# First slots scaled from the layer norm's variance and turned inside attention; seeded gate banks; POOL roots and blends; an unrolled slot loop

### Which function is being tuned?

```python
x = _layernorm(x + attention(x))                  # 16 heads of 64, causal
# second stage: slots = x, P = ctx
Pn = rmsnorm(P, input_norm_w)
k_proj = Pn @ Wk.T
v_proj = Pn @ Wv.T
for _ in range(3):
    sn = rmsnorm(slots, slot_norm_w)
    q_proj = sn @ Wq.T
    scores = einsum('bkd,bmd->bkm', q_proj, k_proj) * D ** -0.5
    attn = softmax(scores, axis=-2)               # over the slots k
    attn = attn / (sum(attn, axis=-1, keepdims=True) + 1e-6)
    updates = einsum('bkm,bmd->bkd', attn, v_proj)
    # GRU cell, h = slots
    r = sigmoid(xr + hr)                          # x* from updates @ wih.T + bih
    z = sigmoid(xz + hz)                          # h* from slots @ whh.T + bhh
    n = tanh(xn + r * hn)
    slots = (1.0 - z) * n + z * slots
x = _layernorm(x + slots)
x = _layernorm(x + moe(x))                        # 8 experts, top 2
```

### Which lines change?

The square sum of a layer-normed row follows from its variance v: its inverse root mean square times the norm's own factor is the inverse root of v(1 + 1e-6) + 1e-11. VectorE computes both inverse roots in one chain and writes the scaled slots before the normed rows; both are turned in attention's PSUM ring, each copied by one ScalarE instruction per quarter (snS, x1S). The slots of the first 8 blocks are no longer scaled or turned in the slot stage. TensorE's bias matmuls are replaced by one seeding of four banks and from block 2 on by a ScalarE copy of the bias into the pair of banks. POOL computes the blends of blocks 0 to 17 (a fourth operation makes z) and the inverse roots, by a power of -0.5, for two blocks at a time. The steps stand unrolled. In ScalarE's step the first tanh now stands ahead of the updates' copy, and the squares, one block later, ahead of the second tanh. The diff, cut to its core:

```diff
-        EXTRA_AFTER = {12: ("c3", "kq0"), 13: ("kq3",), 14: ("vp2",)}
+        EXTRA_AFTER = {12: ("c3", "kq0"), 13: ("kq3", "n0", "n1"), 14: ("vp2", "x0", "x1"), 15: ("n2", "x2")}
...
+        bias_all = carve(pool_k, 4 * D)
+        x1S = pool_k[:, 4096:4096 + N]
+        snS = pool_k[:, 4096 + N:4096 + 2 * N]
+        first_var = full_mask[:, 0:2 * T].rearrange("p (a t) -> p a t", a=2)
+        first_rs = full_mask[:, 2 * T:4 * T].rearrange("p (a t) -> p a t", a=2)
+        halves_neg = full_mask[:, 6 * T:6 * T + 4]
+        first_rt = full_mask[:, 4 * T:6 * T].rearrange("p (a t) -> p a t", a=2)
...
-        RING_BANKS = (0, 1, 6)
+        RING_BANKS = (0, 6, 1)
...
+        LATE = BLOCKS - B8 + 2
...
-                pool.wait_ge(h0_free, j + 1)
+                pool.wait_ge(h0_dve if j % 2 else h0_act, j // 2 + 1)
                 pool.tensor_copy(quarter(x1n, j), quarter(h, j)).then_inc(x1n_ready, 1)
+            def blend(n, b):
+                pool.wait_ge(new_ready, n + 1)
+                hb = h[:, 2 * b:2 * b + 2, :]
+                nb = new[:, b % 2, :, :]
+                pool.tensor_tensor(tmp3, hb, nb, ALU.subtract).then_inc(blend_link, 1)
+                pool.tensor_scalar(z_part, trz[:, b % 2, :, D:2 * D], 0.5, 0.5, ALU.mult, ALU.add).then_inc(blend_link, 1)
+                pool.wait_ge(blend_link, 3 * n + 2)
+                pool.tensor_tensor(tmp3, tmp3, z_part, ALU.mult).then_inc(blend_link, 1)
+                pool.wait_ge(blend_link, 3 * n + 3)
+                pool.tensor_tensor(hb, tmp3, nb, ALU.add).then_inc(h_ready, 1)
+                pool.wait_ge(h_ready, n + 1)
+            def inverse_root(n):
+                t0 = 2 * ((n - 1) % 8)
+                pool.wait_ge(sq_ready, n + 1)
+                pool.tensor_scalar(var[:, t0:t0 + 4], sq[:, t0:t0 + 4], RMS_EPS, None, ALU.add).then_inc(raised, 1)
+                pool.wait_ge(raised, n // 2 + 2)
+                pool.tensor_tensor(r_h[:, t0:t0 + 4], var[:, t0:t0 + 4], halves_neg, ALU.pow).then_inc(r_ready, 1)
+            pool.memset(halves_neg, -0.5).then_inc(raised, 1)
+            pool.wait_ge(x1n_ready, 4)
+            for n in range(LATE):
+                blend(n, n % 8)
+                if n % 2 == 0 and 2 <= n <= BLOCKS - B8:
+                    inverse_root(n - 1)
...
+            def turn_rows(name, rows, ready, q):
+                pe.wait_ge(ready, q + 1)
+                bank = claim(f"{name}{q}")
+                for k in range(4):
+                    last = pe.transpose(bank[:, k * P:(k + 1) * P], rows[:, 4 * q + k, :], ident[:, :])
+                last.then_inc(ring_full, 1)
...
+            def turn_s0(q):
+                turn_rows("n", h, s0_ready, q)
...
+                    turn_s0(0)
+                    turn_s0(1)
                 if n == 14:
                     context_values(2)
-            turn_x1(0)
-            turn_x1(1)
+                    turn_x1(0)
+                    turn_x1(1)
+                if n == 15:
+                    turn_s0(2)
+                    turn_x1(2)
             output(T - 1)
-            turn_x1(2)
-            stay_warm(6, 5)
-            for j in range(4):
-                if j == 2:
-                    turn_x1(3)
-                pe.wait_ge(x1T_free, 2 + 2 * (j // 2))
-                if j == 3:
-                    pe.wait_ge(o_free, T)
+            stay_warm(3, 16)
+            turn_s0(3)
+            turn_x1(3)
+            def turn_h0(j):
...
-            stay_warm(3, 20)
             def turn_slots(n, b):
-                pe.wait_ge(sn_ready, n + 1)
-                wait(pe, snh_ready, n)
+                pe.wait_ge(sn_ready, n - 7)
+                wait(pe, snh_ready, n - 8)
+                if n == 8:
+                    pe.wait_ge(h0_act, 1)
...
+                if n < 8:
+                    pe.wait_ge(ring_free, item["n3"] + 1)
+                    turned = snS[:, 256 * b:256 * b + 256]
+                else:
+                    pe.wait_ge(snh_ready, n - 7)
+                    turned = snh[:, b % 4, 0:256]
                 wait(pe, exB, n)
                 for m in range(2):
                     last = pe.matmul(ps[:, 1, m * 256:(m + 1) * 256], kq[:, (2 * b + m) * P:(2 * b + m + 1) * P],
-                                     snh[:, b % 4, 0:256], start=True, stop=True)
+                                     turned, start=True, stop=True)
...
+            def seed_banks(first):
+                for bank in (first, first + 1):
+                    last = pe.matmul(ps[:, bank, :], ones_b[:, :], bias[:, :], start=True, stop=True)
+                last.then_inc(bias_full, 1)
             def gates(n, b):
                 pe.wait_ge(updT_ready, n + 1)
-                wait(pe, npre_ready, n - 1)
+                if n < 2:
+                    pe.wait_ge(bias_kept, 1)
+                else:
+                    pe.wait_ge(seeded, n - 1)
                 for t in range(2):
                     bank = ps[:, 4 + 2 * (b % 2) + t, :]
-                    pe.matmul(bank, ones_b[:, :], bias[:, :], start=True, stop=False)
-                    pe.matmul(bank[:, 0:3 * D], updT[:, b % 2, t * P:(t + 1) * P], w_ih[:, :], start=False, stop=False)
-                    last = pe.matmul(bank[:, D:4 * D], snh[:, b % 4, 256 + t * P:256 + (t + 1) * P], w_hh[:, :],
-                                     start=False, stop=True)
+                    slots = (x1S[:, 256 * b + t * P:256 * b + (t + 1) * P] if n < 8 else
+                             snh[:, b % 4, 256 + t * P:256 + (t + 1) * P])
+                    pe.matmul(bank[:, 0:3 * D], updT[:, b % 2, t * P:(t + 1) * P], w_ih[:, :], start=False, stop=False,
+                              skip_group_check=True)
+                    last = pe.matmul(bank[:, D:4 * D], slots, w_hh[:, :],
+                                     start=False, stop=True, skip_group_check=True)
                 last.then_inc(g_full, 1)
...
+            def step(n):
+                turn_updates(n, n % 8)
+                if n + 2 < BLOCKS:
+                    score_slots(n + 2, (n + 2) % 8)
+                if n + 1 < BLOCKS:
+                    update_slots(n + 1, (n + 1) % 8)
+                if 8 <= n + 3 < BLOCKS:
+                    turn_slots(n + 3, (n + 3) % 8)
+                if n == 0:
+                    pe.wait_ge(h0_act, 2)
+                    pe.wait_ge(h0_dve, 2)
+                    seed_banks(6)
+                gates(n, n % 8)
+            score_slots(0, 0)
             pe.wait_ge(biases, 1)
-            pe.wait_ge(h0_free, 4)
-            for k in range(-3, 3):
-                step(k, k)
-            with pe.Fori(0, ITERS - 1) as it:
-                for k in range(3, 11):
-                    step(8 * it + k, k)
-            for k in range(8 * (ITERS - 1) + 3, BLOCKS):
-                step(k, k)
+            seed_banks(4)
+            pe.wait_ge(ring_free, len(order))
+            for j in range(4):
+                if j == 3:
+                    pe.wait_ge(o_free, T)
+                turn_h0(j)
+            score_slots(1, 1)
+            update_slots(0, 0)
+            pe.wait_ge(h0_dve, 1)
+            for n in range(BLOCKS):
+                step(n)
...
-                stats(g0, g1, None, OUT_EPS)
+                for g in range(g0, g1):
+                    last = dve.bn_aggr(mv[:, g, :], st[:, g, :])
+                link(last)
+                dve.tensor_scalar(first_var[:, 0, g0:g1], mv[:, g0:g1, 1], OUT_EPS, None, ALU.add)
+                link(dve.tensor_scalar(first_var[:, 1, g0:g1], mv[:, g0:g1, 1], 1.0 + RMS_EPS, RMS_EPS * OUT_EPS,
+                                       ALU.mult, ALU.add))
+                rsqrt(None, first_var[:, :, g0:g1], first_rs[:, :, g0:g1], first_rt[:, :, g0:g1])
+            def first_slots(g0, g1):
+                for g in range(g0, g1):
+                    last = dve.tensor_scalar(h[:, g, :], xg[:, g, :], mv[:, g, 0:1], first_rs[:, 1, g:g + 1],
+                                             ALU.subtract, ALU.mult)
+                    if g % 4 == 3:
+                        last.then_inc(s0_ready, 1)
...
+                    first_slots(0, 8)
+                if n == 12:
                     first_norm(0, 8)
                 if n == 13:
                     first_scale(8, 12)
+                    first_slots(8, 12)
+                if n == 14:
                     first_norm(8, 12)
             link(residual(T - 1))
             first_scale(T - GL, T)
+            first_slots(T - GL, T)
             first_norm(T - GL, T)
...
-            def squares(t, i):
-                return dve.tensor_tensor_reduce(sq_out[:, i * D:i * D + D], h[:, t, :], h[:, t, :], 1.0, 0.0,
-                                                ALU.mult, ALU.add, sq[:, t:t + 1])
-            def slot_scale(t0, t1, base, first=True, last=True):
-                if first:
-                    link(dve.tensor_scalar(var[:, t0:t1], sq[:, t0:t1], 1.0 / D, RMS_EPS, ALU.mult, ALU.add), base)
```

(158 more changed lines are left out.)

10 lines of the change are left out of this document (7 added, 3 removed).

### Where does the old version spend its time?

One profiled execution on the slowest core, in us unless ns is written; L12 is line 12 of the kernel. 1 busy time (PEld: TensorE's weight loads), 2 busy tenths in 40 slices (PEclk: granted clock), 3 DMA queues, 4 the chain that ended last, 5 costly groups with the idle time before them and its releaser, 6 DMA issues.

```text
span 502.5 us, 12916 instructions
## 1 busy us (share of the span) xinstructions
PE 416.4 (83%) x5141; PEld 324.9 (65%) x5153; DVE 327.5 (65%) x1040; ACT 223.9 (45%) x523; POOL 140.2 (28%) x173
## 2 busy tenths in 40 slices
PE   4769999999999997799999999975775999889200
PEld 1447787887887783577777777744334999788200
DVE  5545776676798947568898898988883342223154
ACT  3778766666645332455665666431200323322001
POOL 4559100000030001000000000141047777777641
PEclk9999999999999997999999999997657999988755
DMA  6750000000000300000000000001102344431162
GB/s 186 197 168 3 3 4 4 3 3 4 3 5 5 79 10 1 1 1 0 3 1 0 0 0 1 0 2 42 42 12 47 92 99 120 106 94 54 52 167 84
DMA packets 27265, 21.29 MB, mean 42 GB/s; under 512 B 3014, under 2 KB 23628, under 8 KB 27212
## 3 DMA queue, kind: packets, MB, share of 16 engines
q1 hardware_dynamic: 21964, 14.24, 10.0%
q0 software_dynamic: 2560, 5.25, 4.1%
q10 hardware_dynamic: 2688, 1.05, 0.9%
HBM read 13.71 MB, written 6.82 MB: 41 GB/s over the span
## 4 chain that ended last, share of the span: by engine, by line
PE 45%; DVE 20%; POOL 16%; issue 7%; ACT 7%; DMA 3%; SPq 1%; ACTq 0%; DVEq 0%; POOLq 0%
POOL pool_x L456 8%; POOL results L467 8%; PE ps L749 5%; PE ps L750 5%; PE ps L589 4%; PE ps L720 4%; PE ps L517 4%; PE ps L731 3%; PE ps L576 3%; PE ps L519 3%; PE ps L518 3%; PE ps L560 3%; DMA xg<-results 2%; PE ps L787 1%; DVE hot_lo L1273 1%
## 5 line engine op out<-in xcount | busy, mean ns | idle before, releaser
L1575 ACT ACTIVATE hT<-ps 128x640 f32<-128x640 f32 x32 | 22.6, 705 | 76.5 <-PE ps L519 76.2
L456 POOL DMA_INDIRECT pool_x<-x_rows,t_src x40 | 40.2, 1006 | 17.8 <-issue 11.9
L467 POOL DMA_INDIRECT results<-pool_a,t_dst x40 | 39.1, 978 | 12.2 <-issue 12.2
L435 POOL TENSOR_TENSOR wqkv<-wqkv,pool_x 128x256 f32<-128x256 f32 x7 | 5.0, 723 | 132.6 <-DVE wqkv L1133 132.6
L859 PE MATMUL ps<-cpr,hT 128*128 128x128 f32 x280 | 36.0, 293 | 4.8 <-DVE pool_a L1321 4.8
L749 PE MATMUL ps<-w_ih,pool_k 128*128 128x384 f32 x96 | 38.8, 486 | 1.3 <-ACT pool_k L1516 0.7
L750 PE MATMUL ps<-w_hh,pool_a 128*128 128x384 f32 x96 | 38.8, 486 | 0.0
L859 PEld LDWEIGHTS ps<-cpr,hT 128*128 128x128 f32 x280 | 35.0, 208 | 5.6 <-DVE pool_a L1321 5.6
L589 PE MATMUL ps<-wo,ctxT 128*128 128x128 f32 x256 | 32.6, 280 | 0.7 <-DVE ctxT L971 0.7
L498 PE MATMUL ps<-ones_b 128*128 128x512 bf16 x86 | 27.6, 487 | 5.8 <-DMA xg<-in_x 5.8
L517 PE MATMUL ps<-lnT_hi,w_hi 128*128 128x512 f32 x64 | 28.4, 444 | 3.9 <-DVE lnT_lo L933 1.7
(11 more groups left out here) (267 smaller groups left out, 1065.2 us busy)
## 6 DMA issues: line engine op xcount, KB each, us to landing
results<-zeros SPq DMA_DIRECT2D x4, 512.0 KB, 4.6
cfc<-in_L_ffn_c_fc SPq DMA_DIRECT2D x8, 256.0 KB, 2.8
cpr<-in_L_ffn_c_proj SPq DMA_DIRECT2D x8, 256.0 KB, 3.8
wqkv<-in_L_attn_qkv_kernel SPq DMA_DIRECT2D x6, 256.0 KB, 4.1
xg<-in_x SPq DMA_DIRECT2D x16, 64.0 KB, 2.7
x_rows<-pool_v SPq DMA_DIRECT2D x2, 512.0 KB, 3.2
xg<-results SPq DMA_DIRECT2D x4, 256.0 KB, 5.8
ctx_t<-results ACTq DMA_DIRECT2D x4, 256.0 KB, 6.3
```

What stands on the lines that cost most here:

```text
L456: pool.indirect_dma_start(xe[:, c, :], None, x2_rows[:, :], bass.IndirectOffsetOnAxis(t_src[:, c:c + 1], 0)).then_inc(ld_xe[e], 16)
L467: pool.indirect_dma_start(results[:, :], bass.IndirectOffsetOnAxis(t_dst[:, c:c + 1], 0), eo[:, r, j, :], None).then_inc(returned[r], 16)
L1575: act.activation(hT[:, r, f, :].rearrange("p (b n) -> p b n", b=2), ps[:, b0:b0 + 2, 0:CAP // 2], ACT.Gelu).then_inc(gelu_done, 1)
```

### How fast was the old version?

| | us |
|---|---|
| time, median of 3 runs | 505.78 (504.35 to 508.07) |
| the profiled execution's own time | 504.44 |
| its span in the profile | 502.5 |
| mean granted clock of TensorE | 0.921 |

### Faster or slower?

New time over old: 0.958, so faster.

| | before | after |
|---|---|---|
| time, median | 505.06 us (503.55 to 508.07, 4 runs) | 484.15 us (483.29 to 484.83, 4 runs) |
| span of the profiled execution | 502.5 us | 482.8 us |
| ratio after/before | | 0.958, 95% interval 0.953 to 0.963 |

What follows compares the result with a forecast made beforehand. Between attention's end and the second norm, the kernel was taken as bound first by a serial hand-over, then by TensorE. 505.8 - 7 (hand-over) - 12 (loop) = 487 us, range 481 to 496.

Steps and rivals of the forecast that it cites:

- 7 us from the hand-over: Between attention's end and the first gates: net gain of 7 us, after what attention's end and the first scores give back.
- 12 from the loop: Loop over the blocks: 13 to 14 us from 24 steps, 12 us because the last steps give less.
- TensorE stays the limit at 5.0 us a step: In the loop: TensorE remains the limiting engine, at about 5.0 us a step.
- The two bias matmuls cost 0.25 us each, 0.45 a step: In each loop step on TensorE: two bias matmuls of about 0.25 us each go, so 0.45 us a step leaves.
- The first eight blocks lose their turns, 0.4 us each, 3 us in all: In the loop on TensorE: the first eight blocks lose four transposes each, about 0.4 us.
- The last steps give less: End of the loop: DVE blends again beside the statistics, so 12 us instead of 13 to 14.
- First score at 193.5, then about 1 us lost to turning h back and seeding between the first scores: Start of the slot stage: first score near 193.5 us instead of 202.17; turning h back and seeding banks cost about 1 us.
- Attention's end gives back 1 to 1.5 us: End of attention: twelve more transposes, four more copies and sixteen row scalings cost 1 to 1.5 us.
- 8 to 9: Hand-over from attention to the slot stage: an earlier first score gains 8 to 9 us before give-backs.
- ScalarE rises to 4.4 us, its seed taking 1.0 us; POOL's work takes 3.3 us: Loop step: ACT, at 3.4 us, gains a 1.0 us seed, so 4.4 of 5.0 us; POOL needs an estimated 3.3 us.
- VectorE drops to near 3 us a step: In the loop: DVE, busy 46.81 us in ten steps, drops to near 3 us a step.
- The way to lose it was that ScalarE's seed would not overlap its wait for the candidate: In the loop: without that overlap ACT or POOL's blend needs 5.7 us a step; loop 7 us longer, time 506 us.

### Why was the prediction right, and where it was not?

The forecast was 487 us out of 505.8: 7 us from the hand-over and 12 from the loop. The measured time is 484.15 us, 20.9 less than the 505.06 us of the kernel before: about 10 us at the hand-over and 10 in the loop. The main causes are two: a shorter chain of work between attention and the first gates, and two matmuls less a step on TensorE, in a loop where VectorE was relieved too. The total came within 3 us of the forecast in part because its terms missed in opposite directions, the hand-over by 2 to 3 us and the loop by 2.

**The hand-over (9.0 us by the two traces, about 10.3 at an equal clock).** Before, the slots of block 0 could be scored only after the last normed rows had been turned, regrouped, turned back, squared and their roots taken; from the last output matmuls of attention to the first score it took 18.4 us, in the changed kernel 8.3, because the scaled rows come straight from the layer norm's variance. To the first gates it took 27.8 us and takes 16.7. With bias matmuls and blends both put back the kernel still took 492.3 us, 2.9% less than before (2.4 to 3.4): that is this part and the slot turns that fell away, with POOL's roots and the unrolled steps still in. The new hand-over was not run without the rest; its 10 to 11 us are read from the traces.

**The loop (10 us).** TensorE was its limit and was relieved of two bias matmuls a step, 0.43 us: a step went from 5.42 to 4.99 us with TensorE busy in all of it. With the matmuls alone put back, the changed kernel took 493.5 us and its steps 5.42 again. From the gates of block 0 to those of block 20 it gave 10.3 us: twenty intervals of 0.43 us, and another 0.43 in each of the first four, which have no slots to turn (4.56 us). The last three steps gave 0.3 us back.

Point by point:

- *TensorE stays the limit at 5.0 us a step.* Right: 4.995. *The two bias matmuls cost 0.25 us each, 0.45 a step*: 0.43 measured. Twice 0.25 is 0.5, so the 0.45 was not worked out from the row that it cites, but it was the better figure.
- *The first eight blocks lose their turns, 0.4 us each, 3 us in all.* The size per block was right (4.99 against 4.56 us), the count was not: the loop turns block n+3 in step n, so the turns of blocks 0 to 2 lay ahead of the loop, that of block 3 ahead of the first gates, and only those of blocks 4 to 7 between gates. Four intervals profit, 1.7 us. This is the mis-sized term that made most of the difference between the loop's 12 us and the 10 measured.
- *The last steps give less.* Right: from the gates of block 20 to those of block 23 it took 15.9 us before and takes 16.2 now; VectorE, with blends and the next norm's statistics, is busy for 14.2 and 14.5 us of that, and its last two maxima follow each other at the same distances (6.03 and 6.32 us before, 6.08 and 6.31 now). TensorE's granted clock also fell to 0.52 there (312.06 to 314.55 us), after it had waited 1.53 us for VectorE; before it had waited 1.11 us at that place and kept 1.00. That cost little: from the turn of block 22's updates to the gates of block 23 it took 6.8 us before and takes 6.9.
- *First score at 193.5, then about 1 us lost to turning h back and seeding between the first scores.* The score came at 194.2. The second half missed in sign: from first score to first gates it took 9.4 us and takes 8.4, since the turns and copies of blocks 1 to 3, which stood there too, are gone. That is the 2 us by which the hand-over, at 9.0 us, was underestimated. *Attention's end gives back 1 to 1.5 us*: 2.1 us in these two traces, but 0.8 us between two traces that both show the full granted clock up to there; the changed kernel's trace shows 0.84 between 150 and 156 us. Traces of unchanged attention differ among themselves by 2.3 us at this point, so a single pair cannot size this term. The forecast's own terms, 8 to 9 less 1 to 1.5 less 1, make about 6.3 us; the 7 was rounded up.
- *ScalarE rises to 4.4 us, its seed taking 1.0 us; POOL's work takes 3.3 us*: 4.29, 1.03 and 3.28.
- *VectorE drops to near 3 us a step.* Wrong: 4.0 us. The forecast took the blend's and the roots' operations off and left the others as long as they were. Two of the others doubled (426 to 847 ns, 418 to 912 ns), namely those whose two inputs both come from SBUF, while POOL's blend ran. It cost nothing, since VectorE had a us to spare. That a kernel with all blends on VectorE takes 484.2 us shows that POOL's blends contribute nothing to the gain.
- *The way to lose it was that ScalarE's seed would not overlap its wait for the candidate.* In the kernel before, with seeds and POOL's roots but the squares at the end of ScalarE's step, a step settled at 5.07 us instead of 4.99, held by a chain between ScalarE and VectorE that runs through the squares and the seed. So the danger was real, but at about 0.08 us a step and not 0.7. No run changed that order alone.

What the prediction did not see is that VectorE, read as 46.81 us busy in 54.24 (86%), was at its limit as well. The seeded banks alone made the kernel before faster by only 0.6% (ratio 0.991 to 0.997) and its 20 steps by 3.3 us in all: steps with a piece of a root chain on VectorE stayed at 5.44 us. POOL's roots alone gave nothing (1.000, 0.998 to 1.003). Both together gave 1.2% (0.986 to 0.991), and 7.9 us over the 20 steps. The forecast of the loop rested on TensorE alone; it came out because the change happened to relieve both, which was luck as far as the prediction goes.

The unrolling gave nothing that the traces show: a step of the kernel before is the same 5.42 us inside its hardware loop and across its ends, and with all engines' steps unrolled and the bias matmuls and blends put back it is 5.42 us again. Unrolling was not run by itself.

### What carries over to other kernels?

Before costing an engine at its busy share, lay its instructions of one period side by side: work that comes in bunches (here root chains in six of eight steps) can fill single periods on an engine that is 86% busy on average, and then relieving the limit alone buys half or less of what it buys together with the other (0.6% against 1.2% here). Before a difference of a us or two between two traces is given to a change, look at the granted clock ahead of it and at other traces of the same code (here 2.3 us apart at one event). When a stage's first input is a function of a statistic already at hand, as an RMS factor is of a layer norm's variance, the hand-over chain can be cut before its transposes. Moving elementwise work to POOL saves VectorE less than that work's own time when VectorE's remaining operations read two tensors from SBUF; check those before counting on it.

### What did the runs show of the hardware?

In the loop of the changed kernel VectorE's two operations with both inputs in SBUF took twice their time while POOL's blend ran; in the changed kernel's timeline (start, duration) the overlap is plain:
```profile
246.85 0.73 POOL L451 TENSOR_TENSOR pool_k<-pool_k 128x256 f32<-128x256 f32 x1
...
246.97 0.89 DVE L1180 TENSOR_TENSOR pool_k<-pool_x,pool_k 128x256 f32<-128x256 f32 x1
...
247.66 0.79 POOL L453 TENSOR_TENSOR wqkv<-pool_k 128x256 f32<-128x256 f32 x1
...
247.79 0.94 DVE L1166 TENSOR_TENSOR pool_k<-wqkv,r_h 128x256 f32<-128x256 f32 x1
```
Each of the two starts 0.12 to 0.13 us after a POOL operation and ends 0.28 us after it; with the blends on VectorE they take 0.43 and 0.42 us. POOL's own operations nearly kept their time (729 ns, where the one of that size in the kernel before took 723; 788 for the last one, which begins while VectorE's operation still runs). A VectorE operation of that size with one input from PSUM did not change: 424 ns beside POOL's blend and 424 ns without it. The Trainium skill, page "SBUF — State Buffer", section "Who interferes with whom", says that a VectorE instruction with two SBUF inputs contends with a POOL instruction that reads SBUF, and that the order of issue decides which of the two is blocked. The trace agrees: POOL's operation started first both times, and VectorE's is the long one. It ends 0.28 us after POOL's, less than the 0.42 us that it takes alone, so by these records it is not held for its whole length.

A power of -0.5 over only 4 elements a partition took POOL 1.04 us, and 0.28 us the addition before it. VectorE's whole chain for six elements, 12 operations of about 0.16 us, is longer, about 2 us in sum, and stood on the engine whose time was short.

TensorE's granted clock fell from the upper of its two levels (2.4 GHz) to the lower (1.2 GHz) for a few us in some traces and not in others of the same code up to there. In the changed kernel's trace it was 1.00 from 153 to 154 us, 0.52 in the next and 0.50 up to 157 us; TensorE had stood idle for 1.41 us until 152.68, where in the trace of the changed kernel with its blends back on VectorE it stood idle for 0.87 us at that place and kept 1.00. From one chunk's output matmuls to the next it took 9.9 us with the lower clock and 8.2 in the three other traces of the changed attention. So a difference of 1.7 us arose ahead of the stages that the change was made for.
